# Writing out the image loop, waiting per score bank, and reordering the filter units in a fused attention and spectral-filter kernel

## What was changed

The Python loops of SyncE, TensorE, ScalarE and VectorE over images 0 to 6 are now unrolled when the program is built, with constants in place of registers (GpSimd keeps its hardware loop). The score matmul of bank hp waits for the exponential of bank hp of the window before instead of for all four. In the filter table eight PSUM banks rotate in place of four; a matrix unit's matmuls write PSUM with the filter's column as the outer dimension, so that `mid` and `rest` are read in storage order and the matmul writes at a stride of 16 elements; and a pair of lag units follows every fifth matrix unit, the first of them after the 34th, in place of all 14 behind the 64.

```diff
--- before.py
+++ after.py
@@ -309,7 +309,7 @@
                         sp.dma_start(spec_d[:, bass.ds(b, 1), c, half * 2048:(half + 1) * 2048].rearrange("f a n -> f (a n)"),
                                      ustage[:, s % 2].rearrange("p a n -> p (a n)")).then_inc(u_stored[s % 2], 16)
 
-                with sp.Fori(0, NIMG - 1) as b:
+                for b in range(NIMG - 1):
                     whole_image(b, False)
                 whole_image(NIMG - 1, True)
                 sp.wait_ge(x2_stored, 16 * NIMG + 16 * FREE)
@@ -406,8 +406,8 @@
                 def scores(b, w):
                     gw = NWIN * b + w
                     pe.wait_ge(gathered, gw + 1)
-                    pe.wait_ge(exp_done, 4 * gw + 4)
                     for hp in range(NHP):
+                        pe.wait_ge(exp_done, 4 * gw + hp + 1)
                         rows = slice(32 * hp, 32 * hp + 32)
                         nc.tensor.matmul(ps[:, hp, 0:TOPK * WT], qz[rows, w].rearrange("p s t -> p (s t)"), ksel[rows, w % NBUF, :],
                                          start=True, stop=True).then_inc(s_ready, 1)
@@ -528,7 +528,7 @@
                 pe.wait_ge(x_loaded, 16)
                 for k in range(NW + 2):
                     norm_step(0, 0, k)
-                with pe.Fori(0, NIMG - 1) as b:
+                for b in range(NIMG - 1):
                     whole_image(b, False)
                 whole_image(NIMG - 1, True)
 
@@ -625,7 +625,7 @@
 
                 for k in range(NW + 1):
                     norm_step(0, 0, k)
-                with act.Fori(0, NIMG - 1) as b:
+                for b in range(NIMG - 1):
                     whole_image(b, False)
                 whole_image(NIMG - 1, True)
 
@@ -737,7 +737,7 @@
 
                 for k in range(NW + 2):
                     norm_step(0, 0, k)
-                with dve.Fori(0, NIMG - 1) as b:
+                for b in range(NIMG - 1):
                     whole_image(b, False)
                 whole_image(NIMG - 1, True)
 
@@ -798,14 +798,32 @@
             NM = 2 * UN * NMC
             GF = 512 // (2 * JL)
             NG = (NFA + GF - 1) // GF
-            NUNIT = NM + 2 * NG
-
-            def group(u):
-                g = (u - NM) // 2
-                return g * GF, min(GF, NFA - g * GF)
+            EVERY = 5
+            FROM = NM - EVERY * NG
+            order = []
+            for k in range(NM):
+                order.append(("matrix", k))
+                if k >= FROM and (k - FROM) % EVERY == EVERY - 1:
+                    order += [("lag", 2 * ((k - FROM) // EVERY) + half) for half in range(2)]
+            NUNIT = len(order)
+            place = {name: u for u, name in enumerate(order)}
+            assert NUNIT == NM + 2 * NG
+
+            def matrix_unit(u):
+                k = order[u][1]
+                return k // (2 * UN), k % (2 * UN)
+
+            def lag_unit(u):
+                return order[u][1] // 2 * GF, min(GF, NFA - order[u][1] // 2 * GF), order[u][1] % 2
+
+            def is_matrix(u):
+                return order[u][0] == "matrix"
 
             def width(u):
-                return 512 if u < NM else group(u)[1] * 2 * JL
+                return 512 if is_matrix(u) else lag_unit(u)[1] * 2 * JL
+
+            def by_filter(tile):
+                return tile.rearrange("p (e d) -> p d e", e=EU)
 
             def lag_half(odd, c):
                 return ps[0:NFA, 4 + 2 * c + odd, 0:RF // 2 * KF], lags[:, odd, c].rearrange("p s k -> p (s k)")
@@ -831,7 +849,7 @@
                     sp.wait_ge(matu_zeroed, 1)
                     for m in range(NMC):
                         if m >= 2:
-                            sp.wait_ge(unit_ready, 2 * UN * (m - 1))
+                            sp.wait_ge(unit_ready, place["matrix", 2 * UN * (m - 1) - 1] + 1)
                         cols = slice(m * MC, (m + 1) * MC)
                         for dst, src in ((mat[0:64, m % 2, :], mp_d[:, cols]), (mat[64:128, m % 2, :], mm_d[:, cols]),
                                          (matu[0:12, m % 2, :], mu_d[:, cols])):
@@ -870,28 +888,34 @@
                                              start=True, stop=True).then_inc(lag_ready, 1)
                     pe.wait_ge(sel_ready, 2)
                     for u in range(NUNIT):
-                        if u < NM:
-                            if u >= 4:
-                                pe.wait_ge(hi_done, u - 3)
-                                pe.wait_ge(rest_done, u - 3)
-                            m, rem = u // (2 * UN), u % (2 * UN)
+                        if is_matrix(u):
+                            if 4 <= u < 8:
+                                pe.wait_ge(lag_staged0, 2)
+                                pe.wait_ge(lag_staged1, 2)
+                            if u >= 8:
+                                pe.wait_ge(hi_done, u - 7)
+                                pe.wait_ge(rest_done, u - 7)
+                            m, rem = matrix_unit(u)
                             odd, part_e = rem // UN, slice(rem % UN * EU, (rem % UN + 1) * EU)
                             if rem == 0:
                                 pe.wait_ge(mat_loaded[m % 2], 48 * (m // 2 + 1))
                             src, srcu = (v[:, m % 2].rearrange("p (d e) -> p d e", e=C)[:, :, part_e] for v in (mat, matu))
+                            out = by_filter(ps[:, u % 8, :])
                             for g in range(3):
-                                nc.tensor.matmul(ps[32 * g:32 * g + 32, u % 4, :], sel[:, odd, 32 * g:32 * g + 32], src, start=True, stop=True)
-                            nc.tensor.matmul(ps[KB:KP, u % 4, :], selu[:], srcu, start=True, stop=True).then_inc(unit_ready, 1)
-                        elif u % 2 == 0:
-                            if u == NM:
+                                nc.tensor.matmul(out[32 * g:32 * g + 32], sel[:, odd, 32 * g:32 * g + 32], src, start=True, stop=True)
+                            nc.tensor.matmul(out[KB:KP], selu[:], srcu, start=True, stop=True).then_inc(unit_ready, 1)
+                        else:
+                            f0, nf, odd = lag_unit(u)
+                            if odd:
+                                continue
+                            if f0 == 0:
                                 pe.wait_ge(lag_copied, 2)
-                            pe.wait_ge(hi_done, u - 2)
-                            pe.wait_ge(rest_done, u - 2)
-                            f0, nf = group(u)
+                            pe.wait_ge(hi_done, u - 6)
+                            pe.wait_ge(rest_done, u - 6)
                             for f in range(nf):
                                 for odd in range(2):
                                     half = slice(RF * odd, RF * odd + RF)
-                                    last = nc.tensor.matmul(ps[0:KP, (u + odd) % 4, f * 2 * JL:(f + 1) * 2 * JL],
+                                    last = nc.tensor.matmul(ps[0:KP, (u + odd) % 8, f * 2 * JL:(f + 1) * 2 * JL],
                                                             lagr[half, f0 + f], lagw[half, f0 + f, :], start=True, stop=True)
                             last.then_inc(unit_ready, 2)
 
@@ -913,7 +937,7 @@
                             act.wait_ge(unit_ready, u + 1)
                             if u >= 2:
                                 act.wait_ge(rest_done, u - 1)
-                            nc.scalar.activation(hi[:, u % 2, 0:width(u)], ps[0:KP, u % 4, 0:width(u)], ACT.Copy).then_inc(hi_done, 1)
+                            nc.scalar.activation(hi[:, u % 2, 0:width(u)], ps[0:KP, u % 8, 0:width(u)], ACT.Copy).then_inc(hi_done, 1)
                         if u >= 1:
                             v = u - 1
                             act.wait_ge(rest_done, v + 1)
@@ -962,25 +986,25 @@
                     v.tensor_scalar(selu[:], selu[:], col[:, 7:8], None, ALU.mult).then_inc(sel_ready, 1)
                     for u in range(NUNIT + 1):
                         if u < NUNIT:
-                            w, lv = width(u), (2 if u < NM else 0)
+                            w, lv = width(u), (2 if is_matrix(u) else 0)
                             dve.wait_ge(hi_done, u + 1)
                             if u >= 2:
                                 dve.wait_ge(split_done, u - 1)
                             v.scalar_tensor_tensor(rest[:, u % 2, 0:w], hi[:, u % 2, 0:w], part[:, lv:lv + 1],
-                                                   ps[0:KP, u % 4, 0:w], ALU.mult, ALU.add).then_inc(rest_done, 1)
+                                                   ps[0:KP, u % 8, 0:w], ALU.mult, ALU.add).then_inc(rest_done, 1)
                         if u >= 1:
                             q = u - 1
-                            w, lv = width(q), (2 if q < NM else 0)
+                            w, lv = width(q), (2 if is_matrix(q) else 0)
                             dve.wait_ge(mid_done, q + 1)
                             dve.wait_ge(rest_done, q + 1)
-                            if q < NM:
```

(9 more changed lines are left out.)

## The program it belongs to

```python
# conv layer: layernorm over channels, then routed window attention, 8 images of 56x56, 128 channels
logit = einsum('npc,nqc->npq', q_win * SCALE, k_win)           # 49 x 49 windows
topk_logit, r_idx = top_k(logit, 4)
kv_sel = kv_pix[r_idx]                                         # 4 windows of 64 pixels for each window
attn = softmax(einsum('bmqc,bmkc->bmqk', q_h * SCALE, k_sel))  # 8 heads of 16
o = einsum('bmqk,bmkc->bmqc', attn, v_sel)
x = x + ((o + lepe) @ W_o + b_o)
# ffn layer: layernorm over 3136 tokens, then 16 spectral filters
Uf_p = rfft(u); Uf_m = rfft(u * sgn); Vf = rfft(phi)           # n = 8192, causal convolution
out = einsum('btkd,k,kde->bte', U_plus, s, Mpp) + einsum('btkd,k,kde->bte', U_minus, s, Mpm) + lags by M_u
t = t + sum over 4 prefix lengths of out * straight_through_weight
```

## Baseline

| | |
|---|---|
| time, median of 3 | 3466.62 us (3464.71 to 3474.32) |
| the profiled execution's own time | 3469.66 us |
| its span | 3467.9 us |
| mean granted TensorE clock | 0.962 |
| PE busy | 3042.3 us, 88% of the span |
| DVE busy | 2287.9 us, 66% |
| ACT busy | 1977.5 us, 57% |
| POOL busy | 860.6 us, 25% |
| instructions | 154,571 |
| moved by the two instruction queues | 8.63 + 1.94 MB |
| one attention window, second image | 3.12 us (406.17 less 403.05) |
| one attention window, last image | 3.18 us (1855.03 less 1851.85) |
| one matrix unit of the filter table | 1.93 us (2105.04 less 2103.11) |

### Its profile

The page is one execution under the profiler, slowest core; times in us unless marked ns, Lnnn a source line. Parts: engine busy times, 40 slices in busy tenths (PEclk is TensorE's granted clock), DMA queues, the critical chain, the costliest instruction groups (busy, mean ns, idle before and its releaser), DMA issues. The chain is left out here.

```text
span 3467.9 us, 154571 instructions
## 1 busy us (share of the span) xinstructions
PE 3042.3 (88%) x63836; PEld 2294.0 (66%) x63836; DVE 2287.9 (66%) x4158; ACT 1977.5 (57%) x4218; POOL 860.6 (25%) x2722
## 2 busy tenths in 40 slices
PE   6888888888888888888888855899999999999798
PEld 3654655655646646646646510788888888888698
DVE  4876866866866857857767759565666666666344
ACT  4865865856856847847747735454555555555211
POOL 2531522513503504505415310011111111111000
PEclk9999999999999999999999979799999999999899
DMA  1221221221221221121121162122233222332597
GB/s 35 47 61 57 46 68 50 46 72 46 46 81 36 46 82 38 44 77 44 38 82 44 47 119 54 44 82 82 83 90 93 82 82 82 95 90 78 143 249 245
DMA packets 209847, 262.35 MB, mean 76 GB/s; under 512 B 28585, under 2 KB 187637, under 8 KB 200635
## 3 DMA queue, kind: packets, MB, share of 16 engines
q1 hardware_dynamic: 209083, 251.77, 26.7%
HBM read 122.23 MB, written 78.08 MB: 58 GB/s over the span
## 5 line engine op out<-in xcount | busy, mean ns | idle before, releaser
L578 ACT ACTIVATE shared<-ps,nmax 128x256 f32<-128x256 f32 x1568 | 614.1, 475 | 264.4 <-DVE nmax L661 264.4
L1293 DVE COPY gf<-psb 128x512 f32<-128x512 f32 x800 | 515.6, 686 | 325.4 <-PE psb L1125 316.8
L1232 ACT ACTIVATE gf<-psb 128x512 f32<-128x512 f32 x800 | 435.4, 595 | 448.4 <-PE psb L1125 448.2
L661 DVE TENSOR_REDUCE nmax<-ps 128x2 f32<-128x512 f32 x784 | 504.5, 685 | 244.8 <-PE ps L412 244.8
L335 POOL COPY ksel<-kT 128x64 f32 x1568 | 299.6, 233 | 754.3 <-DVE kT L692 656.2
L1125 PEld LDWEIGHTS psb<-vcur,ms 114*128 114x128 bf16 x12800 | 401.3, 98 | 82.8 <-issue 81.0
L1125 PE MATMUL psb<-vcur,ms 114*128 114x64 bf16 x12800 | 445.3, 193 | 11.6 <-issue 11.6
L424 PE MATMUL ps<-ident,shared 128*128 128x128 f32 x3136 | 439.1, 284 | 7.6 <-ACT probT L587 7.4
L347 POOL COPY vsel<-vtok 64x256 f32 x784 | 333.0, 450 | 438.9 <-PE ps L440 435.1
L424 PEld LDWEIGHTS ps<-ident,shared 128*128 128x128 f32 x3136 | 344.4, 143 | 141.0 <-issue 131.9
L412 PE MATMUL ps<-ksel,shared 32*128 32x256 f32 x3136 | 286.7, 435 | 167.8 <-ACT shared L578 154.4
(11 more groups left out here) (131 smaller groups left out, 3730.1 us busy)
## 6 DMA issues: line engine op xcount, KB each, us to landing
vsel<-vtok SPq DMA_DIRECT2D x784, 64.0 KB, 1.9
spectrum_scratch<-shared SPq DMA_DIRECT2D x32, 792.0 KB
product_scratch<-zst SPq DMA_DIRECT2D x99, 256.0 KB, 3.3
xin<-spectrum_scratch SPq DMA_DIRECT2D x49, 512.0 KB, 5.4
mix<-const_part_join_dram SPq DMA_DIRECT2D x49, 512.0 KB, 5.0
yin<-product_scratch SPq DMA_DIRECT2D x48, 384.0 KB
xs<-in_x_dram SPq DMA_DIRECT2D x8, 1568.0 KB, 6.5
x_scratch<-xs SPq DMA_DIRECT2D x8, 1568.0 KB, 6.0
```

What stands on the lines that cost most here:

```text
L578: nc.scalar.activation(prob[:, w % 2, hp, :], ps[:, hp, 0:TOPK * WT], ACT.Exp, bias=nmax[:, w % 2, hp:hp + 1]).then_inc(exp_done, 1)
L661: nc.vector.tensor_reduce(nmax[:, w % 2, 2 * a:2 * a + 2], ps[:, 2 * a:2 * a + 2, 0:TOPK * WT], AX.X, ALU.max, negate=True).then_inc(max_d ...
L1232: nc.scalar.activation(dst, src, ACT.Copy).then_inc(g_evac1, 1)
L1293: nc.vector.tensor_copy(dst, src).then_inc(g_evac0, 1)
```

## Timing with the edit

Run time went down by 4.3%.

The changed kernel takes 3320.57 us (median of 4 runs, 3315.07 to 3324.62) against 3467.15 us before: the ratio is 0.957, with a 95% interval of 0.9557 to 0.9583, or 146.6 us less. The profiled execution took 3321.8 us with a span of 3320.0 us.

What follows compares the result with a forecast made beforehand. It took a chain of waits to bound attention windows, TensorE's "issue" time the loop ends, and VectorE the filter stage. Gains of 86 + 19 + 47 = 152 us, less 7 for imperfect overlap, gave 3322 us, range 3270 to 3385.

Steps and rivals of the forecast that it cites:

- The windows: Attention windows: a wait per bank cuts each from 3.12 to about 2.9 us; 392 times 0.22 us give 86 us.
- a second chain of waits: Attention: ScalarE's transpose copies hold back the next transposes; two windows need 5.67 us, one 2.85, about 2.9 with two-tap windows.
- the next transposes cannot start before about 3.55 us: Attention: ScalarE's transpose copies start 2.94 us after the scores, the first takes 0.55 us, and the next transposes wait.
- The loop ends: Seven image-loop ends: TensorE stands 3.39 us in "issue"; writing out removes some 2.7 us of each, 19 us.
- The filter stage: Filter table, paced by VectorE: faster recombinations give 32 us and interleaved lag units some 15 us, 47 us in all.
- 0.5 us off each of 64 matrix units: Filter table: recombinations of 1277 ns, against 744 ns read in order, lose about 0.5 us of a 1.93 us unit; 32 us.
- 15 us for the interleaved lag units: Filter table: lag matmuls alone take about 37 us; interleaved, VectorE's 1.4 us for each of 14 units stays; some 15 us go.
- The 93 ns for a lag matmul: Filter table: lag matmuls run alone behind the matrix units at 93 ns each, about 37 us for 396.
- imperfect overlap: Whole kernel: 7 us taken off the 152 us sum of gains.
- The way to a slower end: Whole kernel: slower windows (+21 us) and filter stage (+37 us), less 19 us, end near 3505 us; chance of slower 0.03.
- all windows at the 3.18 us of the written-out last image: Attention, slower case: the score chain stays closed and 343 windows lose 0.06 us each, 21 us.
- strided PSUM writes that make TensorE the limit of the filter stage: Filter table, slower case: strided writes make TensorE limit a filter unit at about 2.5 us, +37 us.

## Review

### Why the prediction was right, and where a step was not

The main cause of the gain is the wait per bank in the attention windows (the scores of a bank wait for that bank's exponential instead of for all four): of 146.6 us the windows hold 79.7 (1214.4 to 1134.7 us), and with this wait alone the kernel took 3401.45 us against 3464.86.

**The windows, 86 us forecast, 79.7 measured.** The forecast was a window of 2.90 us in place of 3.12, because a second chain of waits would stop the gain before TensorE is full. The 2.90 us came true, the chain did not. The step that failed: "the next transposes cannot start before about 3.55 us" after a window's scores, held back by ScalarE's copies of the transposes before. In a kernel that copies only half of the columns a copy took 405 ns in place of 618, and two windows still took 5.80 us. What holds them is the fourth exponential: the score matmul of the fourth bank waits for it, and transposes, values and the next scores follow on TensorE in program order. In the traces the medians add up: 0.68 us from the end of the fourth exponential to the first transpose, 2.05 to the scores of the window after, 0.77 to the first maximum, 0.73 to the first exponential, 1.57 to the end of the fourth, 5.80 us for two windows. With the fourth exponential cut to half its columns the last term fell to 1.46 us and the pair to 5.69 (5.71 in the median of all), though that kernel as a whole, 3315.55 us, can't be told from the changed one. The two chains lie so close (5.67 us forecast for the wrong one, with a copy taken at 0.55 us in place of 0.618) that the number could not tell them apart; that 2.90 came out right was luck, and only the runs showed it. Off the pattern the copies do count: with half of their columns the whole kernel took 3303.65 us, 17 us less. The 6 us short of 86 are no more than the windows of two traces of the same attention code differ (1134.7 and 1140.9 us).

**The loop ends, 19 us forecast, 14.5 measured; an entry of 11.4 us was missed.** The time from an image's last matmul to the next image's first, summed over seven, fell from 20.8 to 6.3 us. The last of the seven ends was 0.89 us before the change too, as the loop falls through there; the other six gave 2.4 us each, where the forecast counted 2.7 us seven times. The prediction overlooked that the way from the window sums (the first matmuls of an image) to the first score also gets shorter, from 28.6 to 26.8 us in most images, which the last image before, already written out, had shown (26.8 us). By the Trainium skill, "Runtime: NRT & Kernel Launch", section "Instruction fetch mechanics", a taken branch out of the fetched window must fetch its target before execution goes on. The trace agrees: the 3.39 us of "issue" behind a loop end are gone once there is no branch, and the 0.89 us that are left end with ScalarE. That section also calls the cost of going from one block of straight code to the next mostly hidden. The instruction queues moved 9.74 MB in place of 10.57, and the changed kernel shows no loss by it; whether it has a part in the 20.1 us that writing out alone costs the windows, no run tells.

**The filter stage, 47 us forecast, 41.3 measured.** The forecast took 0.5 us off each of 64 matrix units (32 us) and 15 us for the interleaved lag units. The term that was mis-sized is the first: its 1277 ns for a recombination (the last VectorE operation of a unit) is a mean with one operation of 8.26 us in it, which stood beside a long GpSimd copy; the usual one took 1.16 us. At 745 ns after the change that is 0.42 us less, and the unit went from 1.93 to 1.51 us by just that. With the lag units put last again the stage took 177.4 us, so the column order with its eight banks is worth 27.9 us and the interleaving 13.4. The 93 ns for a lag matmul, from which the 15 us were worked out, is a price at a granted clock of 0.50 (2175 to 2215 us before); it fits there because all of the lag units ran at that clock.

**The sum.** The forecast had 152 us of gains less 7 us for imperfect overlap, 145 us; the stages gave 146.9. That the end, 3322 us forecast and 3320.57 measured, is nearer than its parts is luck: 6.3 us too much for the windows, 5.7 for the filter stage and 4.5 for the loop ends are offset by the missed 11.4 us and the 7 us taken off.

**The way to a slower end**, named at 3505 us, had two halves: all windows at the 3.18 us of the written-out last image, and strided PSUM writes that make TensorE the limit of the filter stage. That a written-out window takes 3.18 us is true, but only where the next scores wait for all four exponentials: with the loop written out alone the windows cost 20.1 us more, and with the wait per bank this cost is gone. The strided PSUM writes cost TensorE nothing: in stretches with a granted clock of 1.00 a matmul of a matrix unit took 600 ns before (2086 to 2174 us) and 597 ns in the kernel that writes at the stride with the lag units last (1982 to 2043 us). The mean in the changed kernel is 687 ns against 637 before because of the clock, which was 0.81 over its units (1941 to 2069 us) and 0.93 over those before (2045 to 2174 us): at 1.00 it took 596 ns there too, and at 0.50 about 1.0 us in both kernels (1038 and 1007 ns).

### What to carry to other kernels

When a wait is split by bank, look for what closes the chain next and sum it over two turns of the pipeline: here the last bank still waits, and 59.8 of 139.4 us of idle time came back inside longer score groups. Two changes are not worth the sum of their single gains where one removes the wait that the other lengthens; here they were worth 27.7 us more together, and 20.1 us of that is the lengthening (windows of 3.18 in place of 3.12 us in a written-out loop under the old wait), which the new wait removes. A forecast that meets the number does not show its mechanism; halving the suspected cost tests it. Before a mean is multiplied by its count, it is worth looking for one long instruction in it, and at the granted clock of the stretch that it comes from.

### What the runs showed of the hardware

One recombination on VectorE took 8.26 us in place of 1.16 before, and one took 8.47 us in place of 0.74 after, each beside a long copy on GpSimd (9.19 us before, 8.27 after). Timeline before:

```profile
2069.28 9.19 POOL L856 COPY lagr<-lagt 64x9504 f32<-64x9504 f32 x1 [35.82 <-DMA lagt<-lag_scratch]
...
2070.43 0.75 DVE L969 SCALAR_TENSOR_TENSOR rest<-hi,part,psb 114x512 f32<-114x512 bf16 x1
...
2071.10 8.26 DVE L985 SCALAR_TENSOR_TENSOR ms<-mid,part,rest 114x512 bf16<-114x512 bf16 x1
```

The operation that reads one tensor from SBUF and one from PSUM (L969) ran beside the copy in its usual 0.75 us; the one that reads two from SBUF (L985) ended 0.89 us after it. The Trainium skill, "SBUF — State Buffer", section "SBUF: two separate sides", says that GpSimd and a VectorE operation with two SBUF inputs share a port pair as an exclusive lock and the loser blocks for the whole instruction. The traces agree.

A 128x512 fp32 matmul that writes PSUM with neighbouring elements 64 bytes apart took 597 ns and one that writes in order 600 ns, both at a granted clock of 1.00. The same page says in its section "Door 1: The DMA port swizzle" that a non-contiguous PSUM access slows matmuls significantly. Here it doesn't, and the measurement decides.

VectorE's usual recombination of 114x512 elements took 1.16 us while it read its two SBUF inputs at a step of 32 elements, and 0.745 us in order.
